# MoE norm as one VectorE pass, expert and router weights used uncentred, split first load, eleven warm matmuls, new order of work

### What is the reference?

```python
x = x + tanh(g_xattn[0]) * L0_xattn(layernorm(x), ctx, Wq, Wk, Wv, Wo)                 # A
x = x + tanh(g_ffn[0])   * L0_ffn(layernorm(x), router_weight, router_bias, w_gate, w_up, w_down)  # B
x = x + tanh(g_xattn[1]) * L1_xattn(layernorm(x), ctx, W, b)                           # C
x = x + tanh(g_ffn[1])   * L1_ffn(layernorm(x), U1, V1, b1, U2, V2, b2)                # D

def L0_ffn(x, ...):                                   # B
    combine = route(x, router_weight, router_bias)    # sigmoid, group and expert choice, normalised, times 2.5
    for e in range(16):
        out = out + combine[:, e:e + 1] * ((silu(x @ w_gate[e].T) * (x @ w_up[e].T)) @ w_down[e].T)
```

### What was edited?

- Block B's norm becomes one VectorE instruction per tile, (x minus mean) times rstd, in place of ScalarE's scaling by rstd. The router, gate and up weights are used as they were loaded: their centring matmuls (one of 16 columns and four of 512) and the five ScalarE copies are gone.
- The first load (256 KB) is split in two: the centring matrix and the query weights, and the first chunk of transposed x.
- Warm matmuls at the start: 5 and then 6 single ones, before 5 and 2. Eight stand in the last part, as before.
- The first two key and value products go before the first query product, and their copies before the query copy.
- The stage lists of GpSimd, VectorE, ScalarE and TensorE are reordered throughout; a few waits on semaphores are added for it.

The diff, cut in the middle of the long stage lists:

```diff
--- before.py
+++ after.py
@@ -129,7 +129,6 @@
         X = sb("X", [P, ALL_TILES, D])
         ctxM = sb("ctxM", [P, ALL_TILES, D])
         wq_c = sb("wq_c", [P, D])
-        router_c = sb("router_c", [P, EXPERTS])
         wx_c = sb("wx_c", [P, D])
         u1_c = sb("u1_c", [RANK, P])
         w_ff = sb("w_ff", [P, FF])
@@ -195,6 +194,7 @@
         ff = sb("ff", [P, FF_CHUNKS, CT])
         qT = sb("qT", [P, CT])
 
+        s_first = sem("s_first")
         s_head = [sem("s_head0"), sem("s_head1")]
         s_kvin = [sem("s_kvin0"), sem("s_kvin1")]
         s_x = [sem(f"s_xin{c}") for c in range(CHUNKS)]
@@ -210,8 +210,7 @@
         s_tanh, s_b2g, s_half, s_eps = sem("s_tanh"), sem("s_b2g"), sem("s_half"), sem("s_eps")
         s_zeroed, s_padded = sem("s_zeroed"), sem("s_padded")
         s_wo, s_wdown_g, s_v2 = sem("s_wo"), sem("s_wdown_g"), sem("s_v2")
-        s_wqP, s_wq, s_routerP, s_routerW = sem("s_wqP"), sem("s_wq"), sem("s_routerP"), sem("s_routerW")
-        s_wgP, s_wg, s_wuP, s_wu = sem("s_wgP"), sem("s_wg"), sem("s_wuP"), sem("s_wu")
+        s_wqP, s_wq = sem("s_wqP"), sem("s_wq")
         s_wxP, s_wx, s_eoP, s_eo, s_keysP, s_keys = (
             sem("s_wxP"), sem("s_wx"), sem("s_eoP"), sem("s_eo"), sem("s_keysP"), sem("s_keys"))
         s_beoP, s_beo, s_u1P, s_u1, s_wffP, s_wff = (
@@ -326,7 +325,8 @@
         @block.sync
         def _(sp):
             xv = x.rearrange("(n p) d -> p n d", p=P)
-            sp.dma_start(w_head[:, 0:XT0 + W[0]], head[:, 0:XT0 + W[0]]).then_inc(s_head[0], 16)
+            sp.dma_start(w_head[:, 0:XT0], head[:, 0:XT0]).then_inc(s_head[0], 16)
+            sp.dma_start(w_head[:, XT0:XT0 + W[0]], head[:, XT0:XT0 + W[0]]).then_inc(s_first, 16)
             sp.dma_start(X[:, 0:FIRST[1], :], xv[:, 0:FIRST[1], :]).then_inc(s_x[0], 16)
             sp.dma_start(w_head[:, XT0 + W[0]:], head[:, XT0 + W[0]:]).then_inc(s_head[1], 16)
             sp.dma_start(w_late[:], late).then_inc(s_late, 16)
@@ -466,45 +466,45 @@
             rstd("A", 0)
             attn_value_product(0)
             attn_product(1)
+            down_scale(0)
+            down_scale(1)
             rstd("B", 0)
             rstd("A", 1)
-            down_scale(0)
-            down_scale(1)
+            down_scale(2)
             attn_value_product(1)
+            rstd("A", 2)
             value_fold(1)
-            down_scale(2)
             attn_product(2)
             attn_fold(2)
+            down_scale(3)
             rstd("B", 1)
...
@@ -536,6 +536,15 @@
                 for t in range(sizes(n)[c]):
                     ins = V.bn_aggr(b["mv"][:, c, t, :], b["st"][:, c, t, :])
                 ins.then_inc(s_stats[n], 1)
+
+            def xs_norm(c):
+                b = NORM["B"]
+                dve.wait_ge(s_rstd["B"], c + 1)
+                if c >= 1:
+                    dve.wait_ge(s_xnP["B"], c)
+                for t in range(SIZES[c]):
+                    V.tensor_scalar(xs["B"][:, t * D:(t + 1) * D], X[:, FIRST[c] + t, :], b["mv"][:, c, t, 0:1],
+                                    b["rstd"][:, c, t:t + 1], ALU.subtract, ALU.mult).then_inc(s_xs["B"], 1)
 
             def a_score_product(c):
                 dve.wait_ge(s_queryP, c + 1)
@@ -719,10 +728,14 @@
 
             def b_weight_sum(c):
                 dve.wait_ge(s_picked, c + 1)
+                if c >= 1:
+                    dve.wait_ge(s_wguard, c)
                 V.tensor_reduce(r_sum[:, 0:SIZES[c]], r_weight[:, 0:SIZES[c], 0:EXPERTS], AX.X, ALU.add).then_inc(s_wsum, 1)
 
             def b_sum_guard(c):
                 dve.wait_ge(s_wsum, c + 1)
+                if c >= 1:
+                    dve.wait_ge(s_wrec, c)
                 V.tensor_scalar(r_sume[:, 0:SIZES[c]], r_sum[:, 0:SIZES[c]], 1e-20, None, ALU.add).then_inc(s_wguard, 1)
 
             def b_sum_reciprocal(c):
@@ -789,41 +802,45 @@
                 dve.wait_ge(s_xb, u + 1)
                 V.tensor_tensor(urows(u), bankD(u)[:, CT:CT + UW[u]], xb[:, slots(u)], ALU.add).then_inc(s_x4, 1)
 
+            norm_stats("A", 0)
             a_score_product(0)
-            norm_stats("A", 0)
+            norm_aggregate("A", 0)
             a_scores0(0)
-            norm_aggregate("A", 0)
             a_scores1(0)
             a_softmax_max(0)
             a_softmax_shift(0)
             a_softmax_sum(0)
             a_softmax_rec(0)
+            a_softmax_norm1(0)
             a_softmax_norm0(0)
-            a_softmax_norm1(0)
             a_value_product(0)
+            a_value_share(0)
             a_value0(0)
-            a_value_share(0)
-            norm_stats("A", 1)
             a_score_product(1)
-            norm_aggregate("A", 1)
+            a_scores0(1)
+            a_scores1(1)
             a_out(0)
             norm_stats("B", 0)
             norm_aggregate("B", 0)
-            a_scores0(1)
-            a_scores1(1)
+            norm_stats("A", 1)
+            xs_norm(0)
+            norm_aggregate("A", 1)
             a_softmax_max(1)
             a_softmax_shift(1)
+            norm_stats("A", 2)
+            norm_stats("A", 3)
+            norm_aggregate("A", 2)
+            a_softmax_sum(1)
...
+            norm_stats("D", 2)
+            b_weight_sum(3)
+            norm_aggregate("D", 2)
             b_sum_guard(3)
             b_sum_reciprocal(3)
-            c_out(2)
-            norm_stats("D", 2)
-            norm_aggregate("D", 2)
-            b_glu(2, 3)
-            d_out(1)
-            b_hidden(2, 3)
-            b_glu(3, 3)
-            b_hidden(3, 3)
             b_out(3)
             norm_stats("C", 3)
+            norm_aggregate("C", 3)
             norm_stats("C", 4)
-            norm_aggregate("C", 3)
             norm_aggregate("C", 4)
             c_align(3)
             c_max(3)
+            d_out(1)
             c_align(4)
             c_max(4)
             c_sum_reciprocal(3)
+            c_sum_reciprocal(4)
             c_out(3)
             norm_stats("D", 3)
-            c_sum_reciprocal(4)
-            norm_aggregate("D", 3)
             c_out(4)
             norm_stats("D", 4)
+            norm_aggregate("D", 3)
             norm_aggregate("D", 4)
             d_out(2)
             d_out(3)
@@ -1041,18 +1058,6 @@
             def kv_copy_first(t):
                 act.wait_ge(s_kvP, t + 1)
                 S.copy(kv[:, 0, t, :], (psL0, psU)[t][:, 0:2 * D]).then_inc(s_kv, 1)
-
-            def router_copy(c):
-                act.wait_ge(s_routerP, 1)
-                S.copy(router_c[:], psA[:, D:D + EXPERTS]).then_inc(s_routerW, 1)
-
-            def gate_copy(h):
-                act.wait_ge(s_wgP, h + 1)
-                S.copy(w_gate[:, h * 512:(h + 1) * 512], psG[:]).then_inc(s_wg, 1)
-
-            def up_copy(h):
-                act.wait_ge(s_wuP, h + 1)
-                S.copy(w_up[:, h * 512:(h + 1) * 512], psU[:]).then_inc(s_wu, 1)
 
             def wx_copy(c):
                 act.wait_ge(s_wxP, 1)
@@ -1105,14 +1110,14 @@
                     act.wait_ge(s_woP, c)
                 S.copy(valT[:, 0:W[c]], psA[:, 0:W[c]]).then_inc(s_valT, 1)
 
-            def xs_scale(n, c):
-                act.wait_ge(s_rstd[n], c + 1)
-                if c >= 1:
-                    act.wait_ge(s_xnP[n], c if n == "B" else earlier_unit(c))
-                at = 0 if n == "B" else slot(c)
-                for t in range(sizes(n)[c]):
-                    S.activation(xs[n][:, (at + t) * D:(at + t + 1) * D], X[:, first(n)[c] + t, :], ACT.Copy,
-                                 scale=NORM[n]["rstd"][:, c, t:t + 1]).then_inc(s_xs[n], 1)
+            def xs_scale(u):
+                act.wait_ge(s_rstd["D"], u + 1)
+                if u >= 1:
+                    act.wait_ge(s_xnP["D"], earlier_unit(u))
+                for t in range(USIZES[u]):
+                    at = slot(u, t)
+                    S.activation(xs["D"][:, at * D:(at + 1) * D], X[:, UFIRST[u] + t, :], ACT.Copy,
+                                 scale=NORM["D"]["rstd"][:, u, t:t + 1]).then_inc(s_xs["D"], 1)
 
             def xn_copy(n, c):
                 act.wait_ge(s_xnP[n], c + 1)
...
             wq_copy(0)
-            a_q1(0)
             kv_copy_first(0)
             kv_copy_first(1)
+            a_q1(0)
             gate_tanh(0)
-            router_copy(0)
+            a_exp(0)
             kv_copy(1)
-            a_exp(0)
             kv_copy(2)
             kv_copy(3)
+            a_q1(1)
             wx_copy(0)
-            load_exp(1)
             wo_scale(0)
-            a_q1(1)
+            u1_copy(0)
+            eo_copy(0)
             a_valT(0)
-            gate_copy(0)
-            v2_scale(0)
-            eo_copy(0)
-            up_copy(0)
-            xs_scale("B", 0)
-            gate_copy(1)
             xn_copy("B", 0)
-            up_copy(1)
+            a_exp(1)
             b_rexp(0)
-            a_exp(1)
+            wff_copy(0)
             b_silu(0, 0)
...
+            xs_scale(1)
+            b_silu(2, 3)
             xn_copy("C", 2)
```

(230 more changed lines are left out.)

193 lines of the change are left out of this document (90 added, 103 removed).

### What does the profiler show before the change?

How to read it: one execution, slowest core, us unless ns; L and a number is a source line. 1 busy time by engine, 2 the same in 40 slices (tenths; PEclk the granted TensorE clock), 3 DMA queues, 4 the chain that set the end, 5 groups by cost and what they waited for, 6 DMA issues and landing times.

```text
span 110.2 us, 2011 instructions
## 1 busy us (share of the span) xinstructions
PE 103.1 (94%) x583; PEld 79.7 (72%) x583; DVE 80.5 (73%) x271; ACT 68.3 (62%) x156; POOL 54.2 (49%) x67
## 2 busy tenths in 40 slices
PE   7899199899999999999999999999999999989499
PEld 6676149437775586889689786679988698945396
DVE  0049796597999989999999999749987684455311
ACT  0532520779363499460798395976698959399670
POOL 7038134491899950999850796295802022030600
PEclk9999958999999999999999999999999999999999
DMA  2979992000000970006900003921000001000101
GB/s 48 395 233 354 328 321 88 0 0 0 3 12 3 218 163 0 0 6 164 213 10 3 3 6 105 228 54 48 0 0 0 0 9 51 0 0 0 48 6 48
DMA packets 8811, 8.72 MB, mean 79 GB/s; under 512 B 1168, under 2 KB 7744, under 8 KB 8800
## 3 DMA queue, kind: packets, MB, share of 16 engines
q1 hardware_dynamic: 8224, 7.79, 25.8%
q10 hardware_dynamic: 576, 0.80, 2.1%
HBM read 8.01 MB, written 0.57 MB: 78 GB/s over the span
## 4 chain that ended last, share of the span: by engine, by line
PE 69%; DVE 10%; issue 9%; ACT 6%; POOL 5%; POOLq 0%; DVEq 0%; ACTq 0%
PE psY L1513 13%; PE psG L1455 11%; PE psU L1468 10%; PE psG L1309 6%; PE psL L1565 5%; POOL prod L293 2%; PE psA L1442 2%; PE psL L1547 2%; PE psA L1430 2%; PE psA L1436 1%; POOL prod L323 1%; PE psL L1531 1%; DVE prod L293 1%; PE psL L1572 1%; ACT L1162 1%
## 5 line engine op out<-in xcount | busy, mean ns | idle before, releaser
L1455 PE MATMUL psG<-xnTB,w_gate 128*128 128x256 f32 x64 | 16.8, 385 | 0.0
L1468 PE MATMUL psU<-xnTB,w_up 128*128 128x256 f32 x64 | 16.7, 383 | 0.0
L1513 PE MATMUL psY<-w_down,hid 128*128 128x128 f32 x128 | 16.6, 276 | 0.0
L1513 PEld LDWEIGHTS psY<-w_down,hid 128*128 128x128 f32 x128 | 15.6, 192 | 0.7 <-issue 0.4
L1154 ACT ACTIVATE gated<-psG 128x512 f32<-128x512 f32 x16 | 9.5, 595 | 9.7 <-PE psG L1455 9.5
L293 POOL TENSOR_TENSOR prod<-q,kv 128x1024 f32<-128x1024 f32 x4 | 9.4, 2344 | 8.0 <-ACT kv L1043 4.7
L1468 PEld LDWEIGHTS psU<-xnTB,w_up 128*128 128x128 f32 x64 | 11.4, 190 | 2.6 <-issue 1.2
L1455 PEld LDWEIGHTS psG<-xnTB,w_gate 128*128 128x128 f32 x64 | 11.2, 190 | 2.8 <-issue 1.7
L736 DVE TENSOR_TENSOR glu<-gated,psU 128x512 f32<-128x512 f32 x16 | 10.7, 672 | 1.6 <-PE psU L1468 1.5
L293 DVE TENSOR_TENSOR prod<-psQ,kv 128x1024 f32<-128x1024 f32 x4 | 4.9, 1214 | 8.0 <-ACT kv L1043 7.0
L315 POOL TENSOR_TENSOR prod<-attn,kv 128x1024 f32<-128x1024 f32 x3 | 7.1, 2364 | 6.9 <-DVE attn L588 6.9
(11 more groups left out here) (213 smaller groups left out, 238.6 us busy)
## 6 DMA issues: line engine op xcount, KB each, us to landing
shares<-shares_out SPq DMA_DIRECT2D x12, 256.0 KB, 5.0
X<-in_x SPq DMA_DIRECT2D x4, 128.0 KB, 6.8
w_gate<-in_experts_in SPq DMA_DIRECT2D x1, 512.0 KB, 8.2
w_up<-in_experts_in SPq DMA_DIRECT2D x1, 512.0 KB, 9.1
w_down<-in_experts_out SPq DMA_DIRECT2D x1, 512.0 KB, 9.4
ctxM<-in_ctx_m SPq DMA_DIRECT2D x1, 512.0 KB, 5.6
w_kv<-in_ctx_kv ACTq DMA_DIRECT2D x1, 384.0 KB, 4.6
w_head<-in_head SPq DMA_DIRECT2D x1, 384.0 KB, 5.4
```

The source lines that it names most:

```text
L1455: ins = T.matmul(psG[:, q * W[c]:(q + 1) * W[c]], w_gate[:, pair * P:(pair + 1) * P], xnT["B"][:, 0:W[c]], start=True, stop=True)
L1468: ins = T.matmul(psU[:, q * W[c]:(q + 1) * W[c]], w_up[:, pair * P:(pair + 1) * P], xnT["B"][:, 0:W[c]], start=True, stop=True)
L1513: ins = T.matmul(psY[:, t * D:(t + 1) * D], hid[:, k % 2, q * W[c] + t * P:q * W[c] + (t + 1) * P], w_down[:, PER_STEP[c] * k + q, :], sta ...
```

### How long did it take before?

| what | value |
|---|---|
| time, median of 3 | 111.92 us (111.88 to 113.91) |
| the profiled execution | 111.96 us, span in the trace 110.2 us |
| mean granted TensorE clock | 0.985 of full |
| TensorE matmul busy | 103.1 us (94%) |
| VectorE busy | 80.5 us (73%) |
| ScalarE busy | 68.3 us (62%) |
| GpSimd busy | 54.2 us (49%) |
| gate matmuls, 64 passes of 256 columns | 16.8 us |
| up matmuls, 64 passes of 256 columns | 16.7 us |
| down matmuls, 128 passes of 128 columns | 16.6 us |
| warm matmuls, 30 passes | 9.4 us |

### What did the forecast say?

The prediction took TensorE to bound the kernel from the first expert matmul to the last. Minus 2.1, minus 1.75 and plus 0.5 took 111.92 us down by 3.4 to about 108.5 us, range 106.8 to 110.9.

### Did it help?

New time over old: 1.043, so slower.

The changed kernel takes 116.71 us (median of four runs, 116.22 to 117.59) against 112.02 us for the kernel before, timed beside it: a ratio of 1.043, interval 1.035 to 1.051. It is slower by 4.7 us, where 108.5 us was forecast. In some executions TensorE was granted half clock for some microseconds and the time was up to 5.5 us longer than in the fastest execution of the same kernel, so the experiments are compared by executions with a granted clock of 1.0 throughout, or by stretches of a trace at full clock.

The account below looks back on a forecast made before the run.

Parts of the forecast that it names:

- TensorE bounds the kernel from 25 to 96 us: First to last expert matmul: TensorE, nine or ten tenths busy from about 25 to 96 us, sets the time.
- the other two terms together (−1.25): Side products moved into the idle gap, minus 1.75 us, and the kernel's end, plus 0.5 us.
- the first gate product at 23.7 us, minus 2.1: Start: without centring products and with warm matmuls keeping the clock, the first gate product comes 2.1 us sooner.
- two side products move into the idle gap, minus 1.75: Ahead of the first gate product: w_ff and second context products, about 0.87 us each, fill idle time, minus 1.75 us.
- the end, plus 0.5: Behind the last down product: 2.2 us of TensorE work moves there; Gelu and table load give back 2.7 us.
- The counter-case, 113.0 us: Expert stretch: TensorE waits for ScalarE's table switches, 1.28 us each; start gains only 1 us; slower by over 2%: 0.06.

### Why was the prediction wrong?

**The main cause.** VectorE, not TensorE, sets the pace of the first two chunks after the change. From the first router product of chunk 0 to that of chunk 2 the kernel takes 35.6 us where it took 30.5, and these 5.1 us are more than the whole loss: the other stretches sum to −0.8 us. TensorE's busy time between the two marks is nearly the same (30.9 and 30.3 us), VectorE's rose from 28.9 to 34.1, which is 96% of the longer stretch. The chain of waits that ends last runs through VectorE alone from 38.4 to 58.7 us, where in the kernel before it ran through TensorE from 33.0 to 52.6. Nothing behind chunk 2's router makes up for it: in four traces of kernels with the new order, all at full clock from there on (unchanged, with GpSimd held back, with warm products as fillers, with both), the last matmul ends 54.4 to 54.5 us after that mark, whenever the mark comes.

The table has this stretch from traces that are at full clock in it. A router product scores the experts for one chunk of two tiles. "Held" is the time that VectorE instructions took beyond their usual duration, until a GpSimd instruction beside them ended. "Fillers" are four warm matmuls in front of TensorE's waits, "GpSimd held back twice" is two waits that let it start only after VectorE's routing weight of chunk 1 and norm of chunk 2, and "tail put back" has the last units' probability copies and context products ahead of unit 2's feed-forward.

| kernel | router 0 to router 2, us | of it up to router 1 | VectorE busy | held by GpSimd |
|---|---|---|---|---|
| before | 30.5 | 14.9 | 28.9 | 0.2 |
| norm on VectorE, old order, warm products for the centring ones | 32.0 | 15.1 | 31.1 | 1.0 |
| changed kernel with fillers, GpSimd held back twice, tail put back | 34.5 | 15.5 | 32.7 | 1.1 |
| changed kernel with fillers, GpSimd held back twice | 34.6 | 16.5 | 32.7 | 0.9 |
| changed kernel | 35.6 | 15.6 | 34.1 | 3.0 |
| changed kernel with fillers | 36.6 | 15.6 | 35.1 | 4.1 |

An estimate of the parts of the 5.1 us, from these rows:

- The norm pass with the waits that came with it: +1.4 us, in the old order. About 0.8 us of it is time held by GpSimd. As a whole that kernel takes 120.4 us: further on, its norm of chunk 3 stands behind an instruction that waits 1.7 us for a load, TensorE is idle for 2.8 us and half clock follows.
- Two VectorE instructions that stand still until a GpSimd product ends: +2.0 us. The routing weight took 2.28 us instead of 0.19 and ended within 0.06 us of the GpSimd product that started 0.13 us before it. The norm of chunk 2 took 1.53 instead of 0.60. Delaying GpSimd by two waits, with nothing else changed, took the stretch from 36.6 to 34.6 us and the kernel from 115.9 to 114.4 and 114.7 us; with the tail put back too it was 34.5. VectorE stood still for 3.0 us less in these two places and the stretch gained 2.0, as the chain then went through TensorE again in part. The larger of the two waits, the routing weight's, comes from the new order and not from the norm.
- The rest, 1.7 us, is left to the other moves of the new order; no run shows it alone. By the trace, the attention sum of chunk 2 now stands behind a 1.17 us reduction of chunk 3, and chunk 2's norm behind the alignment and the maximum of the first retrieval unit, 0.96 us. With the scaling put back on ScalarE in the new order, VectorE had 3.4 us less to do and chunk 2 still came no sooner (35.9 us, an estimate of 34.2 if its half-clock part is taken out). That is more than the parts above leave to the order. ScalarE's own lateness of 1.2 us with chunk 2's scaling is in it, so the parts are known to no better than about 1 us.

The Trainium skill, "SBUF — State Buffer", section "Who interferes with whom", says that VectorE and GpSimd share one pair of ports as an exclusive lock: an instruction with two inputs in SBUF contends with a GpSimd instruction that reads SBUF, and whoever issued first makes the other wait for its whole length. The trace agrees: 2.28 us for 0.19 beside a GpSimd product of 2.35 us that issued first. The norm and the sum guard, which read one tensor from SBUF and scalars, were held in the same way (1.53 us for 0.60, 1.23 for 0.16). The section also says that a VectorE instruction with at most one SBUF input, outside the two-port modes, does not contend; the trace agrees, with 1.22 us for a 1,024-column product from PSUM that overlapped a GpSimd product of 2.37.

**Step: TensorE bounds the kernel from 25 to 96 us.** This is the step that failed, and the others hang on it. For the kernel before it holds in the main; what failed was to carry it over to the changed kernel, where VectorE sets the pace up to 58.7 us. It was read from TensorE's row of nines alone. VectorE's row, on the same page, was at nines too, and by the windows VectorE had 14.8 us of work in the 15.7 us between the routers of chunks 1 and 2: a slack of under 1 us, into which the change put a norm of 0.60 us a chunk, the two longest waits and the reordered work. The prediction priced the norm only as something that ScalarE no longer does, and gave VectorE no term. In the terms of its sum, by the traces: the start gave −0.2 us for −2.1, the part behind chunk 2's router −0.6 for the other two terms together (−1.25), and the stretch between, which had no term, +5.1.

**Step: the first gate product at 23.7 us, minus 2.1.** Measured 25.63 for 25.82, minus 0.2. The centring products (1.48 and 1.02 us) did leave, and the half clock at 14 to 19 us was gone, as forecast. But their time had been spent in a wait: in the old order without them TensorE stood idle for 2.69 us ahead of the norm's transposes and was then granted half clock. What the first gate product waits for is the reciprocal standard deviation of chunk 0, which GpSimd had ready at 22.85 us before the change and at 22.74 after. Over the traces of kernels with the same start, the first router product lay between 22.85 and 25.67 us, once at 28.87. So one profile doesn't fix this term closer than that.

**Step: two side products move into the idle gap, minus 1.75.** A product moved off TensorE's queue shortens the kernel only where TensorE is what the kernel waits for. Between the routers of chunks 0 and 2 TensorE stood idle for 4.7 us after the change, and for 0.3 before. Behind chunk 2's router, where TensorE is busy throughout, work taken off it did count: the last down product ends at 95.83 us for 95.65, though chunk 2 began 4.9 us later, as 36.0 us lie between the two and not 40.7. The longer tail behind it (18.4 us for 14.3) took 4.1 of these 4.7 us back.

**Step: the end, plus 0.5.** The prediction let 2.2 us of TensorE work move behind the last down product and gave back 2.7 us for a Gelu and its table load. Both sizes were low: TensorE's work behind that product grew by 3.3 us (12.1 to 15.4) and the tail by 4.1, while the stretch ahead of it lost 4.7, so the net of −0.6 us is near by luck. The table load (1.28 us) and the Gelu (0.84) are on the final chain, as was said. The reason was not: they delay the probability copies, but with those copies and the context products put ahead of them, unit 3's context output came 2.7 us sooner (101.3 for 104.0) and the last matmul ended 0.8 us later after the last down product. The final chain is the feed-forward of units 1, 2 and 3 through one PSUM bank, and the load and the Gelu belong to unit 2's: its sum comes 8.05 us after unit 1's in the changed kernel, and 8.84 where the copies and context products stand in front of it. Nor did the table loads all sit in waits before: 1.1 us of the one for Exp, at 97.7 us, was on the final chain.

**The counter-case, 113.0 us.** It had TensorE waiting in the expert stretch for ScalarE's table loads. TensorE did wait there, but for VectorE, so this case named the wrong engine; a loss of over 2% had been given a chance of 0.06. ScalarE was busy for 19.5 of the 35.6 us, table loads included, and its share of the chain that ended last is 6% in both kernels, where VectorE's rose from 10 to 16%.

**What stays open.** Which moves of the new order cost its 1.7 us. Whether the end would be shorter with unit 2's feed-forward ahead of the exponentials of units 3 and 4, as it was; only the copies and context products were put back. Whether the changed kernel would gain with the old order kept for VectorE in the first three chunks and the norm of chunk 3 placed ahead of the instruction that waits for a load; this was not tried.

### What carries over to other kernels?

Read the busy time of every engine in the stretch that a change touches, not only that of the fullest: one that is at 95% beside another at 99% has no room for work that is "moved off" the first. A short VectorE instruction has the price of its own duration only where no GpSimd instruction runs beside it; where it was of a kind that was held here (two inputs in SBUF, or one with scalars, as the norm), count the rest of the GpSimd instruction, and look whether GpSimd can start a little later. Moving an instruction within an engine's list is a change of cost too: the routing weight met the GpSimd product only in the new order. Work that fills a wait is free, and taking it away can cost the clock: see what the engine would do in its place before it is counted as a gain.

### What did the runs show of the hardware?

- VectorE instructions held until a GpSimd instruction ended: the routing weight (128x32, two SBUF inputs) 2.28 us for 0.19, the sum guard (two elements a partition) 1.23 for 0.16, the norm pair (128x128 each) 1.53 for 0.60. A reduction of 1,024 columns (1.21 us) and a product with one operand in PSUM (1.22 us) took no longer beside a GpSimd instruction.
- Half clock came in the middle of the kernel, in two traces right after a gap of TensorE: 2.69 us idle and then half clock from 23 to 29 us (old order without the centring products), 2.76 us idle and then half clock from 77 to 83 us (old order, norm held by GpSimd). The kernel before was granted 0.97 to 1.0, the changed one and its relatives often 0.94 to 0.97, with two slices (about 6 us) at or near half clock at places that changed from run to run. Row of the page for the changed kernel with the old tail:

```profile
PEclk9999999999999559999999999999999999995589
```

  With four warm products in front of TensorE's waits the clock was 1.0 in three of four executions of one kernel, and in two of four of each of the two others that had them. Without them, in the same order, it was 1.0 in 2 of 20 (five kernels). That is a hint and no proof, as the kernels also differ otherwise and the executions are few.
